# A strip-wise attention and FFN stage: the second FFN product moved half a strip later, softmax sums taken by ScalarE

## The chip, the cores and the metric

The program runs on one core of a Trainium2 chip. The metric is the device time of one launch in microseconds (us): the median over runs of the whole program, lower is better. The engines are TensorE (PE; its weight loads are PEld), VectorE (DVE), ScalarE (ACT), GpSimd (POOL) and SyncE (SP, which starts the DMAs). Each runs its own instruction list in order, and they meet only at semaphores.

## The reference

`x` is (4, 128, 64, 64). A group normalisation is followed by three layers, each added to its input; what concerns us is the first two, which one stage computes together.

```python
# layer 0: local attention, 8 heads of 16 channels, window 7 x 7
q = einsum('bchw,oc->bohw', x, Wq);  k, v = the same of the padded x
kh, kw = split(unfold(k), 2);  kp = concat([kh + rel_h, kw + rel_w])
scores = (qg * kp).sum(axis=2);  attn = softmax(scores, axis=-1)    # 49 keys per pixel
out = einsum('bghwn,bgchwn->bgchw', attn, vp)
# layer 1, on tokens of 128 channels
attn = quantum_attn(x, theta)            # running product of cos(x + theta) in groups of 8
x1 = layernorm(x + attn) * gamma1 + beta1
qq = cos(phi) * cos(x1[..., :8])
h = relu(qq @ w1.T + b1)                 # 2048 wide
out = layernorm(x1 + h @ w2.T + b2) * gamma2 + beta2
# layer 2: a spectral (FFT) convolution over 4096 tokens, one of four variants weighted in
```

## The kernel before, in words

The program is a row of stages: preparation, token weights, `strips` (layers 0 and 1), and then four spectral stages for layer 2. Only `strips` and one line of the token weights are touched.

`strips` cuts the four images into 32 strips of 8 rows (512 tokens, four pairs of 8 x 8 patches). The work of one strip is a pipeline over four steps: in step i, the strip i is in attention (`att`), i-1 in the middle part of the FFN block (`mid`: first normalisation, cosines, second normalisation, the vector of 8), i-2 in the wide product (`ffn`), i-3 in the end (`fin`: last normalisations and stores). Each engine has a `*_step(i)` function, written out by hand, that puts these parts in order; steps 0 to 2 are unrolled, 3 to 30 are a loop, the last ones unrolled again. What we call a strip below is one such step, from its first L489 product to the next one.

A step begins with the projections (`pe_project`): the scores' queries L489 into psH and L494 into psT, values L504 into the four banks psS, a turn of the vector of 8 (L582) and of the residual (L513, into psT). `act_copies` copies them out of PSUM. Then come ten sub-steps u. For u = 0 to 7 one eighth of the attention is done: TensorE makes scores (L529) into psS, VectorE adds the mask and takes the row minimum of the negated scores (`dve_max`, L758), ScalarE takes the exponential of four heads (`act_exp`, L663), TensorE transposes the result in two halves (`pe_turn`, L545) through the one bank psT, ScalarE copies the first half out (`act_pt`, L669) and VectorE the second (`dve_pt`, L765), and two sub-steps later TensorE multiplies by the values (`pe_values`, L560) into psO. V has a 17th column of ones per head, so each head's 17th output column is the softmax sum; `dve_out` (L770 to L777) divides by it after every second sub-step.

Between these, `pe_hidden` (L595) makes 128 of the 2048 hidden units at a time in psH, and `act_relu` (L689) copies them to h; each of the 16 waits for the one before. `pe_output` (L605) multiplies hidden tile f by w2 and sums all 16 into psF: in sub-steps 3 to 9, f = 0 to 15, all in the step of its own strip. `dve_fin1` reads psF at the start of the next step, and `pe_back` (L571) later uses the same bank for a transposition back, which `act_tt` copies. VectorE's parts of `mid` and `fin` stand between its attention parts: `fin1` to `fin3` ahead of u = 0, `mid1` at u = 0 to `mid6` at u = 8. ScalarE's two sines (`act_sin`) come after u = 4 and u = 7; Sin and Exp need different activation tables, so each sine is led and followed by a table load. `pe_keys` (L478) makes the next strip's keys at u = 9. SP's `sp_load` and `sp_store` move a strip in and two results out, in turn on one queue; POOL makes windows and keeps three copies of the residual (L450).

Of the kernel before, what the change touches and what calls it, by code (L numbers as in the profile page):

```python
# [17 lines left out]
P = 128  # L18
# [283 lines left out]
def load_token_weights(nc, tok, theta, w1, b1, w2, b2, g1, be1, g2, be2, ident, identb):  # L302


    with ExitStack() as ctx:
# [38 lines left out]
        def _(v):  # L344
# [33 lines left out]
def strips(nc, pers, tok, xn_strips, u_dram, t_dram):  # L378
# [4 lines left out]
    with ExitStack() as ctx:  # L383
# [15 lines left out]
        V = sb("st_V", [HALF, 2 * 2 * NPAIR, HEADS, HC + 1])  # L399
        Sm = [sb(f"st_Sm{s}", [P, 4, KEYS]) for s in range(2)]  # L400
        Pr = [sb(f"st_Pr{s}", [P, 4, KEYS]) for s in range(2)]
        nmax = [sb(f"st_nmax{s}", [P, 4]) for s in range(2)]
        rden = sb("st_rden", [P, HEADS])
# [15 lines left out]
        cell, one_cell = sb("st_cell", [P, 1]), sb("st_one", [P, 1])  # L419
# [6 lines left out]

        names = ("one win_ready strip_in k_ready q_ready v_ready xt_ready k_copied q_copied v_copied xt_copied "
# [54 lines left out]
        def pe_project(pe, i, ffn):  # L482
# [8 lines left out]
            mm.then_inc(S["q_ready"], 1)  # L491
# [57 lines left out]
        def pe_values(pe, i, u):  # L549
# [6 lines left out]
            for j in range(4):  # L556
                g = 4 * s + j
                for q in range(2):
                    for hf in range(2):
                        mm = pe.matmul(psO[64 * q:64 * q + 64, (HC + 1) * g:(HC + 1) * (g + 1)],  # L560
                                       PT[s][:, 2 * j + hf, 64 * q:64 * q + 64],
                                       V[:, 2 * (2 * r + q) + hf, g, :],
                                       start=(hf == 0), stop=(hf == 1))
            mm.then_inc(S["pv_done"], 1)

        def pe_back(pe, k):


            pe.wait_ge(S["t_ready"], k + 1)
            for r in range(NPAIR):  # L570
                mm = pe.transpose(psF[:, r * P:(r + 1) * P], tfin[:, r, :], pers["ident"][:])  # L571
            mm.then_inc(S["tt_ready"], 1)
# [25 lines left out]
        def pe_output(pe, k, f):  # L598

            if f == 0:  # L600

                wait(pe, "tt_copied", k)
# [4 lines left out]
            if f == FT - 1:  # L607
                mm.then_inc(S["ffn_done"], 1)

        def pe_step(pe, i, att=True, mid=True, ffn=True, fin=True, more=True):  # L610
            if att:
                pe_project(pe, i, ffn)
            elif ffn:
                pe_qt(pe, i - 2, False)
            for u in range(10):
# [6 lines left out]
                if fin and u == 1:  # L622
                    pe_back(pe, i - 3)
                if ffn and u >= 3:
                    if u == 3:
                        pe_output(pe, i - 2, 0)
                        pe_output(pe, i - 2, 1)
                    pe_output(pe, i - 2, 2 * (u - 2))
# [4 lines left out]
                if ffn and u >= 3:  # L633
                    pe_output(pe, i - 2, 2 * (u - 2) + 1)
                if more and u == 9:
                    pe_keys(pe, i + 1)
                if att and u >= 2:
                    pe_values(pe, i, u - 2)


        def act_copies(act, i):
# [15 lines left out]
        def act_exp(act, i, u):  # L657
            s = u % 2
# [12 lines left out]
        def act_sin(act, k, n):  # L671
            act.wait_ge(S["sin_in"], 2 * k + n + 1)
            if n == 0:
                act.activation(c[:], arg[:], ACT.Sin, bias=pers["halfpi"][:, 0:1]).then_inc(S["sin_out"], 1)
            else:
                act.activation(fq[:, 2], fq[:, 1], ACT.Sin, bias=pers["halfpi"][:, 0:1]).then_inc(S["sin_out"], 1)

        def act_tt(act, k):
# [4 lines left out]
                     psF[:].rearrange("p (r y x) -> p r y x", y=PQ, x=PQ)).then_inc(S["tt_copied"], 1)  # L683

        def act_relu(act, k, u, n):
            act.wait_ge(S["h_ready"], FT * k + 2 * u + n + 1)
            if u == 0 and n == 0:
                wait(act, "ffn_done", k)
            act.activation(h[:, 2 * u + n, :], psH[:], ACT.Relu).then_inc(S[("relu_even", "relu_odd")[n]], 1)  # L689

        def act_step(act, i, att=True, mid=True, ffn=True, fin=True, more=True):
            if att:
                act_copies(act, i)
            for u in range(9):
# [4 lines left out]
                if fin and u == 1:  # L699
                    act_tt(act, i - 3)  # L700
# [4 lines left out]
                if mid and u == 4:  # L705
                    act_sin(act, i - 1, 0)
                if mid and u == 7:
                    act_sin(act, i - 1, 1)

# [57 lines left out]
        def dve_out(v, ch, i, r):  # L767
            po = psO[:, 0:HEADS * (HC + 1)].rearrange("p (g c) -> p g c", c=HC + 1)
            v.wait_ge(S["pv_done"], 8 * i + 2 * r + 2)
            ch.link(v.reciprocal(rden[:], po[:, :, HC]))  # L770
            v.tensor_tensor(at[:].rearrange("p (g c) -> p g c", c=HC), po[:, :, 0:HC],
# [31 lines left out]
        def dve_mid4b(v, ch, k):  # L803
            norm_apply(v, ch, arg, x1, mvm, vm)

        def dve_mid5(v, ch, k):
            ch.link(v.tensor_tensor(x1[:], x1[:], rows("g1"), ALU.mult))
            ch.link(v.tensor_tensor(x1[:], x1[:], rows("be1"), ALU.add))
            ch.link(v.tensor_copy(fq[:, 0], x1[:, :, 0:NQB]))
# [17 lines left out]
        def dve_fin1(v, k):  # L827
            v.wait_ge(S["ffn_done"], k + 1)
# [5 lines left out]
        def dve_keep_x1b(v, k):  # L834
            v.tensor_tensor(x1b[:], x1[:], rows("b2"), ALU.add).then_inc(S["x1b_kept"], 1)
            v.wait_ge(S["x1b_kept"], k + 1)

# [26 lines left out]
        def dve_step(v, i, att=True, mid=True, ffn=True, fin=True, more=True):  # L864
# [4 lines left out]
            if fin:  # L869
                dve_fin1(v, i - 3)  # L870
            if ffn:
                dve_keep_x1b(v, i - 2)
            if fin:
                dve_fin2(v, fch, i - 3)
                dve_fin2b(v, fch, i - 3)
                dve_fin3(v, fch, i - 3)
            if ffn:
                dve_qt(v, i - 2)
            for u in range(10):
# [4 lines left out]

                if mid and u == 0:
# [1036 lines left out]
```

## Time and profile before

| | |
|---|---|
| median of 3 runs (lowest, highest) | 4736.29 us (4734.28, 4743.96) |
| the profiled execution's own time | 4746.1 us |
| its span, first to last instruction | 4744.3 us |
| TensorE, VectorE, ScalarE, GpSimd busy | 80%, 64%, 47%, 9% of the span |
| mean granted TensorE clock | 0.84 of full |
| a strip is loaded (`sp_load`), from issue to landing | 4.6 us |
| one POOL copy of the residual (L450) | 1.05 us |

Busy time of TensorE is modelled: its records follow one another and overlap at their ends, so prices of TensorE work below are taken from one group's start to the next group's start. The granted clock has two levels, 1.0 (2.4 GHz) and 0.5 (1.2 GHz); a mean between them tells how a stretch is shared. Times on a row of the timeline count from the start of the span.

### The profile page before, as it was taken

What the parts mean: (1) busy time and instruction counts of PE and PEld (TensorE: products, weight loads), DVE (VectorE), ACT (ScalarE), POOL (GpSimd) and SP (SyncE); (2) the same over time, 40 slices, a digit from 0 to 9 for tenths busy, and PEclk for the clock granted to TensorE, in tenths of its full rate; (3) what the DMA queues carried; (4) which work ended last, traced back from release to release, by engine and by line L of the source; (5) the groups of instructions that cost most, each with busy time, mean ns of one, the idle gap of its engine ahead of it and who ended that gap; (6) DMA issues with size and microseconds to landing.
All of it is one profiled execution on the core that took longest, in us unless ns stands there. A gap on an engine that the chain in (4) does not pass through costs nothing. (4 is left out here: it accounts for less than half of the span.)

```text
span 4744.3 us, 146679 instructions
## 1 busy us (share of the span) xinstructions
PE 3794.0 (80%) x60297; PEld 2846.2 (60%) x60297; DVE 3013.5 (64%) x9868; ACT 2251.3 (47%) x4104; POOL 438.4 (9%) x645
## 2 busy tenths in 40 slices
PE   0798898989999898899986323499999989979856
PEld 0566676767677676677764311277777667757631
DVE  4367677676767767676676352377777767767631
ACT  0245444454544545444452111277777767757521
POOL 1000101001010000101000110011111111111100
PEclk9678888888888888888887556699999999999875
DMA  7100000000000000000000436623333343342459
GB/s 273 38 14 17 18 16 19 21 16 18 16 18 16 21 19 16 18 16 18 16 16 11 96 91 174 169 65 74 76 76 76 73 90 68 71 92 70 87 145 257
DMA packets 262337, 296.48 MB, mean 62 GB/s; under 512 B 129917, under 2 KB 196109, under 8 KB 256325
## 3 DMA queue, kind: packets, MB, share of 16 engines
q1 hardware_dynamic: 261777, 289.42, 24.0%
q8 instruction: 333, 5.46, 0.5%
q14 instruction: 195, 1.60, 0.1%
q0 software_dynamic: 32, 0.00, 0.0%
HBM read 155.85 MB, written 133.52 MB: 61 GB/s over the span
## 5 line engine op out<-in xcount | busy, mean ns | idle before, releaser
L1718 DVE COPY cm_W<-cm_ring 128x512 f32<-128x512 f32 x1472 | 956.5, 692 | 292.9 <-PE cm_ring L1587 280.5
L1677 ACT COPY cm_W<-cm_ring 128x512 f32<-128x512 f32 x1472 | 934.2, 700 | 328.1 <-PE cm_ring L1587 326.8
L1607 PE MATMUL cm_Zp<-cm_W,cm_X 128*16 128x128 f32 x23552 | 817.7, 275 | 25.8 <-issue 25.1
L1607 PEld LDWEIGHTS cm_Zp<-cm_W,cm_X 128*16 128x16 f32 x23552 | 583.3, 97 | 129.0 <-issue 46.4
L605 PE MATMUL st_psF<-k_w2T,st_h 128*128 128x128 f32 x4096 | 626.5, 306 | 0.0
L605 PEld LDWEIGHTS st_psF<-k_w2T,st_h 128*128 128x128 f32 x4096 | 551.5, 212 | 83.2 <-issue 82.4
L545 PE MATMUL st_psT<-k_ident,st_Pr 128*98 128x128 f32 x2048 | 401.6, 329 | 211.2 <-ACT st_Pr L663 118.5
L1587 PE MATMUL cm_ring<-cm_V,cm_M 54*128 54x128 f16 x11776 | 510.4, 220 | 67.6 <-DMA cm_M<-mrows 42.6
L663 ACT ACTIVATE st_Pr<-st_Sm,st_nmax 128x196 f32<-128x196 f32 x1024 | 384.8, 447 | 251.2 <-DVE st_nmax L758 250.5
L1587 PEld LDWEIGHTS cm_ring<-cm_V,cm_M 54*128 54x128 f16 x11776 | 347.5, 95 | 256.4 <-issue 209.0
L545 PEld LDWEIGHTS st_psT<-k_ident,st_Pr 128*98 128x98 f32 x2048 | 260.3, 150 | 336.1 <-ACT st_Pr L663 164.8
L765 DVE COPY st_PT<-st_psT 98x512 f32<-98x512 f32 x256 | 176.5, 689 | 323.9 <-PE st_psT L545 323.8
L689 ACT ACTIVATE st_h<-st_psH 128x512 f32<-128x512 f32 x512 | 301.9, 590 | 116.2 <-PE st_psH L595 116.2
L758 DVE CUSTOM_DVE_ANT_0 st_Sm<-st_psS,k_mask 128x196 f32<-128x196 f32 x1024 | 308.4, 357 | 62.9 <-PE st_psS L529 33.0
L560 PEld LDWEIGHTS st_psO<-st_V,st_PT 98*64 98x64 f32 x8192 | 298.0, 151 | 61.0 <-issue 40.5
L560 PE MATMUL st_psO<-st_V,st_PT 98*64 98x17 f32 x8192 | 323.6, 221 | 0.0
L669 ACT COPY st_PT<-st_psT 98x512 f32<-98x512 f32 x256 | 148.9, 582 | 299.3 <-PE st_psT L545 299.3
L645 ACT COPY st_Q<-st_psH 128x512 f32<-128x512 f32 x32 | 18.8, 586 | 542.7 <-PE st_psH L489 542.7
L595 PE MATMUL st_psH<-k_qT,k_w1s 54*128 54x512 bf16 x512 | 229.3, 448 | 46.6 <-ACT st_h L689 27.6
L450 POOL TENSOR_TENSOR st_t0m<-st_t,st_one 128x512 f32<-128x512 f32 x32 | 33.6, 1049 | 1813.3 <-DVE st_t L777 1813.3
L1743 POOL TENSOR_SCALAR cm_X<-cm_X 128x512 f32<-128x512 f32 x46 | 68.6, 1491 | 1300.9 <-DVE cm_X L1699 1300.9
L504 PE MATMUL st_psS<-k_wv,st_xwin 128*98 128x128 f32 x1024 | 185.5, 366 | 0.0
(292 smaller groups left out, 4432.6 us busy)
## 6 DMA issues: line engine op xcount, KB each, us to landing
st_strip<-xn_strips SPq DMA_DIRECT2D x32, 746.0 KB, 4.6
cm_Y<-y_bins SPq DMA_DIRECT2D x46, 512.0 KB, 4.1
zd<-cm_Zs SPq DMA_DIRECT2D x184, 128.0 KB, 4.0
cm_Zt<-zd SPq DMA_DIRECT2D x46, 512.0 KB, 3.7
yinv<-cm_Yi SPq DMA_DIRECT2D x46, 512.0 KB, 3.1
xn_strips<-pr_xpad SPq DMA_DIRECT2D x32, 490.0 KB, 9.9
cm_M<-mrows SPq DMA_DIRECT2D x48, 288.0 KB
y_bins<-fw_y SPq DMA_DIRECT2D x32, 384.0 KB
```

The lines of the kernel that those rows point to most:

```text
L504: mm = pe.matmul(psS[w // 4][0:HALF, (w % 4) * P:(w % 4 + 1) * P], xwin[:, p, HALF * hf:HALF * hf + HALF], pers["wv"][:], start=True, stop ...
L545: mm = pe.transpose(psT[0:HALF, (2 * n + hf) * P:(2 * n + hf + 1) * P], Pr[u % 2][:, 2 * part + n, HALF * hf:HALF * hf + HALF], pers["iden ...
L560: mm = pe.matmul(psO[64 * q:64 * q + 64, (HC + 1) * g:(HC + 1) * (g + 1)], PT[s][:, 2 * j + hf, 64 * q:64 * q + 64], V[:, 2 * (2 * r + q) ...
L595: pe.matmul(psH[:], tok["w1s"][:, P * f:P * f + P], tok["qT"][:], start=True, stop=True)\
L605: mm = pe.matmul(psF[:, r * P:(r + 1) * P], h[:, f, r * P:(r + 1) * P], tok["w2T"][:, f, :], start=(f == 0 and r == 0), stop=(f == FT - 1) ...
L663: ins = act.activation(Pr[s][:, j, :], Sm[s][:, j, :], ACT.Exp, scale=-1.0, bias=nmax[s][:, j:j + 1])
L689: act.activation(h[:, 2 * u + n, :], psH[:], ACT.Relu).then_inc(S[("relu_even", "relu_odd")[n]], 1)
L758: ins = v.tensor_tensor_reduce(Sm[s][:, j, :], psS[j][:, 0:KEYS], pers["mask"][:], -1.0, 3.0e38, ALU.add, ALU.min, nmax[s][:, j:j + 1])
L1587: mm = pe.matmul(ring[n][:, h, P * s:P * s + P], M[r][rows, ECH // 2 * i + s, :], V[unit % 2][rows, r, :], start=(s == 0), stop=False, ski ...
L1607: mm = pe.matmul(Zp[32 * j:32 * j + 16, s // 4, P * (s % 4):P * (s % 4) + P], X[unit % 2][:, n, r, 1 - w:3 - w].rearrange("d v s b -> d (v ...
L1677: act.copy(w_part(r, 2 * k + n, 1), ring[n][:, 1, :].rearrange("d (s c) -> d c s", c=2 * BINS))\
L1718: v.tensor_copy(w_part(r, 2 * k + n, 0), ring[n][:, 0, :].rearrange("d (s c) -> d c s", c=2 * BINS))\
```

## The change

- `pe_output` of a strip is cut in two. f = 0 to 7 stay in the strip's own step, at u = 4 to 8 (one or two each). f = 8 to 12 go into the next step's projections, between the L489 products, and f = 13 to 15 into its u = 0, 1, 2. Every product now raises `ffn_done`; `act_relu` waits for the old value of the tile that it overwrites.
- `fin1` moves from the head of VectorE's step to u = 3, and the rest of `fin` to u = 5 to 9. `pe_back` moves to the end of the step and into psT; `act_tt` follows it.
- `mid1`, `mid1b`, `mid2` move to the head of VectorE's step, ahead of u = 0, the others to u = 0, 1, 2, 4, 6. The first sine moves ahead of u = 0 on ScalarE, the second after u = 5. A tiny Sin ahead of each and a tiny Exp behind it make the table loads happen there, and not at the next use.
- The exponentials of `act_exp` also sum along their row into `den` (`accum_out`); `dve_out` takes its reciprocal from `den` before it waits for the product, V loses its column of ones, the products of L560 have 16 columns for 17. `act_exp` gets a wait on `out_read`, as `den` has two buffers.
- beta1 is folded into b2 once, ahead of the loop; the normalised tile stays in `n0`, and only 8 columns get beta1 for the vector of 8. The step 3 is unrolled too, and the loop runs from 4.

```diff
-        def pe_project(pe, i, ffn):
+        def pe_project(pe, i, ffn, fin):
             for m in range(16):
                 mm = pe.matmul(qb[:, m], pers["LB"][:, m, :], ...)
-            mm.then_inc(S["q_ready"], 1)
+                if fin and m % 4 == 3:
+                    if m == 15:
+                        mm.then_inc(S["q_ready"], 1)
+                    pe_output(pe, i - 3, 8 + m // 4)
+            if fin:
+                pe_output(pe, i - 3, 12)
+                wait(pe, "tt_copied", i - 3)
 ...
-        def pe_back(pe, k):
+        def pe_back(pe, k, att):
             pe.wait_ge(S["t_ready"], k + 1)
+            if att:
+                pe.wait_ge(S["pt_dve"], 8 * (k + 4))
 ...
+        OUT_EARLY = {4: (0,), 5: (1, 2), 6: (3, 4), 7: (5,), 8: (6, 7)}
+        OUT_LATE = {0: (13,), 1: (14,), 2: (15,)}
 ...
-                wait(pe, "tt_copied", k)
+                wait(pe, "ffn_read", k)
 ...
         def act_exp(act, i, u):
+            if s == 0:
+                wait(act, "out_read", 4 * i + r - 1)
             for j in range(4):
-                ins = act.activation(Pr[s][:, j, :], Sm[s][:, j, :], ACT.Exp, scale=-1.0, bias=nmax[s][:, j:j + 1])
+                ins = act.activation(Pr[s][:, j, :], Sm[s][:, j, :], ACT.Exp, scale=-1.0, bias=nmax[s][:, j:j + 1],
+                                     accum_out=den[r % 2][:, 4 * s + j:4 * s + j + 1])
 ...
         def act_sin(act, k, n):
+            act.activation(act_cell[:, 2 * n:2 * n + 1], pers["halfpi"][:], ACT.Sin)
             act.wait_ge(S["sin_in"], 2 * k + n + 1)
 ...
+            act.activation(act_cell[:, 2 * n + 1:2 * n + 2], pers["halfpi"][:], ACT.Exp)
 ...
             if att:
                 act_copies(act, i)
+            if mid:
+                act_sin(act, i - 1, 0)
             for u in range(9):
 ...
-                if mid and u == 4:
-                    act_sin(act, i - 1, 0)
-                if mid and u == 7:
+                if mid and u == SIN_AT:          # SIN_AT = 5
                     act_sin(act, i - 1, 1)
+            if fin:
+                act_tt(act, i - 3)
 ...
         def dve_out(v, ch, i, r):
-            v.wait_ge(S["pv_done"], 8 * i + 2 * r + 2)
-            ch.link(v.reciprocal(rden[:], po[:, :, HC]))
+            ch.link(v.reciprocal(rden[:], den[r % 2][:]))
+            v.wait_ge(S["pv_done"], 8 * i + 2 * r + 2)
 ...
# VectorE's step after: mid1 mid1b mid2 | qt | then, after max(u) and pt(u-1):
# u0 mid3   u1 mid4   u2 mid4b   u3 fin1 keep_x1b out0   u4 mid5 keep_x1   u5 out1 fin2
# u6 mid6 fin2b   u7 out2 fin3   u8 fin4   u9 keys out3 fin4b fin5
# before:   fin1 x1b fin2 fin2b fin3 | qt | u0 mid1  u2 mid1b fin4  u3 fin4b out0 fin5  u4 mid2
# u5 mid3 out1  u6 mid4 mid4b  u7 mid5 out2  u8 mid6  u9 keys out3
```

## Rows read from the trace of the kernel before

**Rows 1.** Stretches, one strip each: length, busy us by engine, PEclk, DMA share, GB/s.
```profile
344.23:413.51 69.28, 61.16 (x695) 47.31 (x692) 52.88 (x244) 35.13 (x70) 6.21 (x12) 0.93 0.07 21
1013.65:1088.93 75.28, 67.65 (x695) 52.68 (x692) 52.74 (x244) 35.18 (x70) 6.20 (x12) 0.84 0.06 18
1088.93:1163.91 74.98, 67.71 (x696) 52.46 (x693) 52.65 (x244) 35.35 (x70) 6.21 (x12) 0.84 0.06 18
```

**Rows 2.** Stretches of the third of these strips, and the last stretch of the first.
```profile
1093.10:1099.90 6.80, 6.80 (x34) 6.80 (x34) 6.11 (x29) 2.06 (x4) 0.00 (x0) 0.50 0.36 114
...
1106.80:1123.80 17.00, 16.59 (x113) 11.32 (x114) 8.15 (x46) 9.93 (x23) 1.02 (x1) 0.50 0.00 0
1123.80:1163.91 40.11, 35.97 (x460) 27.63 (x459) 31.34 (x135) 18.13 (x35) 0.00 (x0) 1.00 0.05 13
...
366.10:413.51 47.41, 42.28 (x539) 32.26 (x537) 38.38 (x179) 23.56 (x48) 0.00 (x0) 1.00 0.05 13
```

**Rows 3.** Timeline of TensorE in the third strip: start, us, instructions, idle before.
```profile
1088.93 3.77 PE L489 MATMUL st_psH<-st_strip,k_LB 128*128 128x32 f32 x32
...
1102.19 0.60 PE L529 MATMUL st_psS<-st_K,st_Q 32*64 32x196 f32 x16
...
1107.06 1.09 PE L545 MATMUL st_psT<-k_ident,st_Pr 128*98 128x128 f32 x4 [2.30 <-ACT st_Pr L663]
...
1119.55 4.97 PE L605 MATMUL st_psF<-k_w2T,st_h 128*128 128x128 f32 x24
```

**Rows 4.** Line 605 alone, a stretch of the first strip: PE, PEld, PEclk, DMA, GB/s.
```profile
359.20:366.10 6.90, 0.00 (x0) 0.00 (x0) 0.51 0.01 2
```

**Rows 5.** Timeline of TensorE, first strip of rows 1, all at clock 1.0.
```profile
375.20 1.13 PE L560 MATMUL st_psO<-st_V,st_PT 98*64 98x17 f32 x32
376.26 0.60 PE L529 MATMUL st_psS<-st_K,st_Q 32*64 32x196 f32 x16
376.79 0.64 PE L545 MATMUL st_psT<-k_ident,st_Pr 128*98 128x128 f32 x4
377.37 0.39 PE L595 MATMUL st_psH<-k_qT,k_w1s 54*128 54x512 bf16 x1
377.68 1.16 PE L605 MATMUL st_psF<-k_w2T,st_h 128*128 128x128 f32 x8
...
407.18 2.05 PE L605 MATMUL st_psF<-k_w2T,st_h 128*128 128x128 f32 x16
409.07 3.46 PE L478 MATMUL st_psS<-st_strip,k_wk 128*128 128x490 f32 x8
412.45 1.13 PE L560 MATMUL st_psO<-st_V,st_PT 98*64 98x17 f32 x32
```

**Rows 6.** Timeline of ScalarE, second strip of rows 1.
```profile
1028.92 1.28 ACT L663 ACT_TABLE_LOAD   x1 [0.47 <-DVE st_nmax L758]
1030.22 1.51 ACT L663 ACTIVATE st_Pr<-st_Sm,st_nmax 128x196 f32<-128x196 f32 x4
```

**Rows 7.** Lines of ScalarE in the third strip: count, busy us, mean ns.
```profile
L689 ACT ACTIVATE st_h<-st_psH 128x512 f32<-128x512 f32 x16 | 9.4, 589 | 2.3 <-PE st_psH L595 2.3
...
L674 ACT ACTIVATE st_c<-st_arg,k_halfpi 128x512 f32<-128x512 f32 x1 | 0.7, 721 | 0.7 <-DVE st_arg L734 0.7
```

**Rows 8.** The program's one summing exponential: minimum, median, maximum ns, and start.
```profile
L1213 ACT ACTIVATE sp_e<-sp_z,sp_zs x1: 297/297/297, 2618.3 to 2618.3; 128x4 f32<-128x4 f32 x1
L1213 ACT ACTIVATION_READ_ACCUMULATOR sp_e<-sp_z,sp_zs x1: 186/186/186, 2618.5 to 2618.5; 128x1 f32 x1
```

**Rows 9.** Timeline of VectorE in the second strip.
```profile
1039.22 0.16 DVE L292 TENSOR_SCALAR st_vm<-st_mvm 128x4 f32<-128x4 f32 x1
...
1042.82 0.88 DVE L714 BATCH_NORM_STATS2 st_stf<-st_tfin 128x6 f32<-128x128 f32 x4
...
1044.30 0.36 DVE L758 CUSTOM_DVE_ANT_0 st_Sm<-st_psS,k_mask 128x196 f32<-128x196 f32 x1
...
1045.44 0.68 DVE L765 COPY st_PT<-st_psT 98x512 f32<-98x512 f32 x1
```

More of the change, by code:

```diff
@@ L402, in strips @@
         nmax = [sb(f"st_nmax{s}", [P, 4]) for s in range(2)]
+        den = [sb(f"st_den{s}", [P, HEADS]) for s in range(2)]
         rden = sb("st_rden", [P, HEADS])
@@ L621, in pe_step @@
                     pe_hidden(pe, i - 2, u, 0)
[L622 to L628, printed above, removed]
+                if fin:
+                    for f in OUT_LATE.get(u, ()):
+                        pe_output(pe, i - 3, f)
+                if ffn:
+                    for f in OUT_EARLY.get(u, ())[0:1]:
+                        pe_output(pe, i - 2, f)
                 if att and 1 <= u <= 8:
@@ L632, in pe_step @@
                     pe_hidden(pe, i - 2, u, 1)
-                if ffn and u >= 3:
-                    pe_output(pe, i - 2, 2 * (u - 2) + 1)
+                if ffn:
+                    for f in OUT_EARLY.get(u, ())[1:]:
+                        pe_output(pe, i - 2, f)
                 if more and u == 9:
@@ L638, in pe_step @@
                     pe_values(pe, i, u - 2)
+            if fin:
+                pe_back(pe, i - 3, att)
         def act_copies(act, i):
@@ L827, in dve_fin1 @@
         def dve_fin1(v, k):
[L828 removed]
+            v.wait_ge(S["ffn_done"], FT * (k + 1))
             wait(v, "u_ready", k)
@@ L908, in dve_step @@
-                if fin and u == 2:
-                    dve_fin4(v, fch, i - 3)
-                if fin and u == 3:
-                    dve_fin5(v, fch, i - 3)
+                if u == 3:
+                    if fin:
+                        dve_fin1(v, i - 3)
+                    if ffn:
+                        dve_keep_x1b(v, i - 2)
+                    if att:
+                        dve_out(v, ach, i, 0)
+                if u == 4 and mid:
+                    dve_mid5(v, mch, i - 1)
+                    dve_keep_x1(v, mch, i - 1)
@@ new lines, in dve_step @@
+                if u == 5:
+                    if att:
+                        dve_out(v, ach, i, 1)
+                    if fin:
+                        dve_fin2(v, fch, i - 3)
+                if u == 6:
+                    if mid:
+                        dve_mid6(v, mch, i - 1)
+                    if fin:
+                        dve_fin2b(v, fch, i - 3)
+                if u == 7:
+                    if att:
+                        dve_out(v, ach, i, 2)
+                    if fin:
+                        dve_fin3(v, fch, i - 3)
@@ L912, in dve_step @@
+                if u == 8 and fin:
+                    dve_fin4(v, fch, i - 3)
+                if u == 9:
+                    if more:
+                        dve_keys(v, i + 1)
+                    if att:
+                        dve_out(v, ach, i, 3)
+                    if fin:
+                        dve_fin4b(v, fch, i - 3)
+                        dve_fin5(v, fch, i - 3)
             assert (not att or ach.n == ATT_LINKS) and (not mid or mch.n == MID_LINKS) and \
@@ L948, in run @@
             step(eng, 2, fin=False)
-            with eng.Fori(3, NSTRIP - 1) as i:
+            step(eng, 3)
+            with eng.Fori(4, NSTRIP - 1) as i:
                 step(eng, i)
@@ L971, in _ @@
         def _(pe):
-            pe.wait_ge(S["one"], 2)
             pe_keys(pe, 0)
```

93 lines of the change are left out of this document (40 added, 53 removed).

## The prediction

> **What bounds the kernel now.** I read the shares by engine, then one strip after another, then stretches of a strip with the granted clock, then the order inside a strip. The stage's strips, but for the first four (32 - 4 = 28), take 75.0 to 75.3 us, 75.1 as the mean of the two shown, and TensorE is busy in 67.7 of 75.0 us of one, VectorE in 52.7 and ScalarE in 35.3 [rows 1]. So TensorE's order and clock set the strip, and its clock is the larger half of what is lost: the same work took 69.28 us in the one early strip that stood at 0.93 of the clock, against 74.98 and 75.28 us at 0.84 [rows 1]. In the steady strip the lower level (1.2 GHz) holds for 6.8 us, from the end of the L489 products, and for 17.0 us, from the 2.3 us in which TensorE waits for the first exponential [rows 2, 3]. It came back at 1123.8 us, behind three L605 products in a row that began at 1119.55, and the 40.1 us that follow, with L605 in every sub-step, stand at 1.0 [rows 2, 3]. The early strip had 1.0 from 366.1 us to its end, 47.4 us, so about 10 us of the lower level (its mean of 0.93 says 69.28 x 0.07 x 2 = 9.7); the steady one has 23.8. Price of the lower level: (74.98 - 69.28) / (23.8 - 9.7) = 0.40 us per us.
>
> **The change, step by step.** Durations on TensorE at 1.0, start to start [rows 5]: scores 0.53, half a turn 0.58 (0.55 taken, some followers start earlier), hidden 0.31, one L605 product 0.95 (two in a row 1.89), values 1.06, keys 3.38. I lay out one strip after the change at 1.0, from its first L489 product, and add the clock at the end.
>
> (a) Projections. L489 is 3.60 (16 products of two records each) [rows 3]. Five L605 products, moved in between: 5 x 0.95 = 4.8. L494 and L504 at L489's pace per record (0.113): 16 records 1.8, 32 records 3.6. With the last copy of V (0.6) the first scores start at 14.4; now they start at 13.3 [rows 3], with L494 and L504 mostly at the lower level. So five products cost 1.1 us here, if the clock stays.
>
> (b) To the first turn. ScalarE copies the residual (0.6, to 15.3), then has the first sine with both loads: 1.28 + 0.2 + 0.72 + 1.28 + 0.2, about 3.6 [rows 6, 7], a relu 0.5, the exponentials. Four of these take 1.51 [rows 6]; the sums add four reads. One read is 0.19, starting 0.1 before its exponential ends [rows 8]; whether the next exponential may start under it no row shows. Bounds: 0 and 4 x 0.19 = 0.75 per sub-step; I take 0.4, the middle, as the row shows an overlap on one side only. The first turn is at 21.3; now 18.1 [rows 3]. Meanwhile TensorE does one L605 product and waits 3 us for the first relu and 1 us for the exponential.
>
> (c) u = 1 and 2, TensorE's own pace: (0.55 + 0.32 + 0.95 + 0.55 + 0.32 + 0.53), a wait of 0.4 for the second exponentials, the same again with values 1.06: scores of u = 3 end at 29.2.
>
> (d) u = 3 hangs on VectorE: after the copy of u = 2 (28.0) `mid4b` takes 3.6, the minimum 1.14 [rows 9], the exponentials 1.9: turn at 34.8. (e) u = 4 and 5 at TensorE's pace with three L605 products: 4.3 + 5.2, to 44.3.
>
> (f) The second sine (3.3 with its loads) follows the exponentials and a relu (44.3), so ScalarE's copy and the half turn behind it are at 48.1. VectorE, 0.7 copy, `mid6` 2.0, `fin2b` 3.6, minimum 1.1, ends at 56.2 (0.7, 3.6 and 1.1 as in [rows 9]; `mid6` is a dozen small instructions, 0.16 each as the first of these rows). Exponentials 1.9: last turn at 58.2. (g) 0.55 + 0.95 + 0.55 + 0.95 + 1.06 + 3.38 + 1.06 + 0.5 (back) = 9.0: the next strip starts at **67.2**.
>
> What hides the rest: the new wait in `act_exp` (for `dve_out` two rounds back) is met 1.2 us early at u = 4 and 4 us at u = 6; behind it stand the exponentials, and the turn waits for them. `ffn_read` ahead of product 0 is met at 34.2, 1.5 us early. L494 now waits for `act_tt` (0.7 into the strip, wanted at 8.4), and `pe_back` for `fin3` (60, wanted at 66.7); behind L494 stands the whole strip, behind `pe_back` the next one. VectorE's `fin4b`, `fin5` run to 5.4 in the next strip, then `mid1` to `mid2` to 14.3, and ScalarE wants `sin_in` at 16.9: 2.6 us of cover; beyond that every us is late on (b). POOL's copy that `mid1` waits for (1.05 us) ends 3 us ahead of it. SP: the stores of a strip come 5 us into the next one, ahead of the load that waits for the queries at about 10; it lands in 4.6 us and its keys are wanted at 62. V's copies keep their size: 0. L560 with 16 columns for 17: 0 to 8 x 1.06/17 = 0.5; I take 0. The folded beta1 takes one 0.69 us addition off VectorE and adds a plain copy: inside (d) and (f), 0 to -0.5. Strip 3, unrolled, only adds instructions to load: 0.
>
> (h) The clock. In (a) the stretch that now falls holds only L489; with L605 between, I take it at 1.0 throughout. But TensorE still waits: 3 + 1 us before the first turn, 1.5 in (d), 2.1 in (f), 3 before the last turn. Now a wait of 2.3 us is where the level falls [rows 2, 3]. I take it low from the first wait through one or two single L605 products (some 6 us) and from the last wait through products 6, 7 (some 4 us): about 10, as in the early strip. 10 x 0.40 = 4.0: a strip of 71.2, rounded up to **71.5** for a short fall after (d) or (f).
>
> Sum: (71.5 - 75.1) x 28 = -101. The unrolled strip 3 now has 69.28 and would have 71.5: +2. Strips 0 to 2 have no products to move, but the sums: 3 x 8 x 0.4 x half on the path = +5. Eight products less in strip 2 (-7.6) stand behind the last one (+7.6). Total -94: 4746.1 - 94 = 4652 for the profiled execution, which is 9.8 above the median: **4642**.
>
> **Rivals.**
> (1) Slower: the clock. Three L605 products in a row are what brought the level back [rows 3], and the change takes it out of u = 3 and thins it elsewhere. If single products don't bring it back, the lower level holds from the first wait to the pair of products at u = 5 (20 to 45, stretched) and again behind the last wait: 27 us, as the row of 17.0 us goes on through turns, scores and values alone. 67.2 + 27 x 0.40 = 78.0, (78.0 - 75.1) x 28 + 9 = +90; with the 24 us of now (67.2 + 9.6 - 75.1) x 28 + 9 = +57. I take +65: 4801. It decides from (75.1 - 67.2) / 0.40 = 20 us of lower level per strip. Against it: in the early strip the level, low from 359.2 us, was back at 366.1 us without one L605 product [rows 4].
> The Trainium skill (TensorE: Matmul & The Clock Gate, PE-mode transpose) says that transposes don't count as busy to the gate; the turns are what is left in u = 1 to 3, so by that rule this rival is the likelier. The row of 17.0 us, which ended behind three L605 products, agrees; the early strip, back at 1.0 with none, does not [rows 2 to 4].
> (2) No change: ScalarE. If a read costs its 0.19 and takes the overlap of the next exponential as well (0.29), a sub-step's exponentials last 2.7, and the five sub-steps that hang on them (u = 0, 1, 3, 5, 7) lose 0.75 each: 71.5 + 3.8 = 75.3, total about 4745 with a few us either way. For it: (b), (d), (f) run through ScalarE. Against it: VectorE's reads, of the same kind, cost nothing visible: 1.14 for four [rows 9].
> (3) The clock hardly falls: 67.2 to 68, total 4530 to 4550. For it: 40 us at 1.0 now with waits of 1 us. Against: the waits of 3 us.
>
> **How the numbers follow.** Forecast 0.43, its own range 4590 to 4700; rival 1 0.27, rival 2 0.18, rival 3 0.09, the rest anything. 0.2%, 9.5 us, is about what a measurement here can tell from no change; of rival 2, 0.10 lies within it, with 0.03 of the rest. Faster: 0.43 + 0.09 + 0.08 of rival 2 = 0.60; within 0.13; slower 0.27. The range from 4570 to 4800 holds the forecast, rival 2 and half of rival 1.
>
> **What would show it.** Strips of about 71.5 us; L489 to the first scores at 14 to 15 us at clock 1.0 with five L605 groups inside; the first turn at 21 to 22; 1.9 us for four exponentials with their reads; waits of TensorE before the first and last turn; about 10 us at 0.5 per strip. A strip with over 20 us at 0.5 makes it wrong by rival 1; four exponentials over 2.5 us, by rival 2; a first turn after 23 because `sin_in` is late, by VectorE's cover in the step head.

## The result: 0.9% slower, and the profile after

The changed kernel takes 4778.38 us (median of 5 runs, 4772.78 to 4795.87) against 4737.11 for the kernel before on the same chip: 1.0086 of its time, 95% interval 1.0064 to 1.0109. I had forecast 4642. The profiled execution has a span of 4776.7 us, 32.4 more than before. Of these the strips from the fifth to the 31st carry 27 x (75.79 - 75.08) = 19.2, the way from the start of the last strip to the next stage 10.5 (7.6 were forecast, for the products that now stand behind it), the first four strips 1.3, the other stages 1.4.

A steady strip of the changed kernel (called "after" below), and the same strip cut where the granted clock changes (length, busy us of PE, PEld, DVE, ACT, POOL, granted clock, DMA share, GB/s); they answer to [rows 1, 2]:

```profile
1177.68:1252.79 75.11, 64.96 (x695) 50.37 (x694) 53.69 (x244) 38.93 (x106) 6.64 (x12) 0.86 0.05 18
1177.68:1195.80 18.12, 14.91 (x146) 14.14 (x144) 13.65 (x54) 6.46 (x11) 1.04 (x1) 1.00 0.22 72
1195.80:1206.00 10.20, 9.87 (x61) 6.04 (x62) 7.40 (x33) 8.19 (x24) 3.52 (x9) 0.50 0.00 0
1206.00:1216.20 10.20, 7.84 (x124) 5.37 (x124) 8.56 (x46) 6.39 (x22) 0.00 (x0) 1.00 0.00 1
1216.20:1219.60 3.40, 3.33 (x13) 2.54 (x14) 1.73 (x12) 2.59 (x9) 0.00 (x0) 0.50 0.00 0
1219.60:1240.10 20.50, 17.41 (x253) 13.06 (x251) 15.40 (x82) 13.20 (x38) 0.00 (x0) 1.00 0.00 0
1240.10:1246.90 6.80, 5.71 (x32) 5.44 (x33) 4.29 (x15) 2.11 (x8) 2.08 (x2) 0.50 0.00 0
```

The projections now stand at 1.00, as forecast; in the kernel before 6.8 of their us were at 0.50. But the lower level comes three times in this strip, 20.4 us in all, where I had put about 10. Each time it comes with a wait of TensorE (its timeline: start, us, instructions, in brackets the wait ahead of it and who ended it; L623 is L605 of before, L558 is L545), to be held against [rows 3]:

```profile
1191.99 0.60 PE L542 MATMUL st_psS<-st_K,st_Q 32*64 32x196 f32 x16
1196.13 0.60 PE L613 MATMUL st_psH<-k_qT,k_w1s 54*128 54x512 bf16 x1 [3.54 <-DVE k_qT L851]
1196.67 2.07 PE L623 MATMUL st_psF<-k_w2T,st_h 128*128 128x128 f32 x8
...
1200.10 1.09 PE L558 MATMUL st_psT<-k_ident,st_Pr 128*98 128x128 f32 x4
...
1216.27 1.09 PE L558 MATMUL st_psT<-k_ident,st_Pr 128*98 128x128 f32 x4 [1.31 <-ACT st_Pr L688]
...
1231.10 0.64 PE L558 MATMUL st_psT<-k_ident,st_Pr 128*98 128x128 f32 x4 [1.52 <-ACT st_PT L695]
...
1241.19 1.09 PE L558 MATMUL st_psT<-k_ident,st_Pr 128*98 128x128 f32 x4 [2.66 <-ACT st_Pr L688]
```

Not every wait brings a fall: in the 18 strips that have the third of these waits (1.30 to 1.54 us) the level stays at 1.00 there, while the shorter one of 1.31 us has a fall.

Over the 27 strips the level is low for 17.1 us (5 strips), 20.5 (13), 27.3 (1) or 30.7 (8), 23.1 in the mean; the kernel before had 23.9 in each. A line through these 27 strips is 68.2 us + 0.33 us for each us at 0.50; no strip has less than 17.1 us, so the 68.2 is an estimate beyond what was measured. At full clock that is one us more than my 67.2, and with my 10 us it is 71.5, the strip I forecast; with 23.1 it is the 75.8 measured.

The long first wait was not where I had it. VectorE's own timeline of the head of this strip:

```profile
1178.43 1.02 DVE L294 TENSOR_SCALAR st_vf<-st_vf 128x4 int32<-128x4 int32 x1
...
1183.17 0.69 DVE L890 SCALAR_TENSOR_TENSOR st_uhl<-st_y,st_uhl 128x512 f16<-128x512 f32 x1
1186.13 0.87 DVE L741 BATCH_NORM_STATS2 st_stm<-st_t0m 128x6 f32<-128x128 f32 x4 [2.27 <-issue]
...
1195.06 0.43 DVE L761 TENSOR_SCALAR st_arg<-st_turns 128x512 f32<-128x512 f32 x1
1195.40 0.68 DVE L851 CAST k_qT<-st_psH 54x512 bf16<-54x512 f32 x1
```

`mid2` ends 17.8 us into the strip and not at 14.3, and `dve_qt`, queued behind it, lets the first hidden product wait 3.54 us. Between the last operation of a strip and the first of the next VectorE pauses 2.27 us ("issue": the trace shows nothing that it waits for).

ScalarE's exponentials with their reads, the first turn's four:

```profile
1198.14 0.45 ACT L688 ACTIVATE st_Pr<-st_Sm,st_nmax 128x196 f32<-128x196 f32 x1
1198.49 0.19 ACT L688 ACTIVATION_READ_ACCUMULATOR st_Pr<-st_Sm,st_nmax 128x1 f32 x1
1198.58 0.45 ACT L688 ACTIVATE st_Pr<-st_Sm,st_nmax 128x196 f32<-128x196 f32 x1
...
1199.82 0.19 ACT L688 ACTIVATION_READ_ACCUMULATOR st_Pr<-st_Sm,st_nmax 128x1 f32 x1
```

From the first to the end of the last read it is 1.87 us (1.9 forecast; 1.51 without reads in [rows 6]): a read costs 0.09 and not its 0.19, since it starts under its exponential and the next one starts under it.

### The profile page after: what moved, and what is told of

It reads as the page before. It is cut to its first block and busy times, and to the rows that moved or that the text cites. A ratio compares the mean times of both kernels' runs of the same rounds, so it can differ in the third digit from the quotient of the medians.

```text
span 4776.7 us, 148395 instructions
## 1 busy us (share of the span) xinstructions
PE 3770.3 (79%) x60297; PEld 2818.8 (59%) x60297; DVE 3040.8 (64%) x9857; ACT 2374.2 (50%) x5260; POOL 450.5 (9%) x644
## 3 DMA queue, kind: packets, MB, share of 16 engines
q1 hardware_dynamic: 261777, 289.42, 23.9%
## 5 line engine op out<-in xcount | busy, mean ns | idle before, releaser
L1644 PE MATMUL cm_Zp<-cm_W,cm_X 128*16 128x128 f32 x23552 | 819.4, 276 | 24.7 <-issue 23.8
L623 PE MATMUL st_psF<-k_w2T,st_h 128*128 128x128 f32 x4096 | 716.2, 332 | 0.0
L623 PEld LDWEIGHTS st_psF<-k_w2T,st_h 128*128 128x128 f32 x4096 | 627.5, 235 | 89.9 <-issue 89.6
L558 PE MATMUL st_psT<-k_ident,st_Pr 128*98 128x128 f32 x2048 | 417.5, 340 | 174.1 <-ACT st_Pr L688 123.7
L688 ACT ACTIVATE st_Pr<-st_Sm,st_nmax 128x196 f32<-128x196 f32 x1024 | 454.8, 447 | 193.0 <-DVE st_nmax L785 191.4
L558 PEld LDWEIGHTS st_psT<-k_ident,st_Pr 128*98 128x98 f32 x2048 | 279.3, 158 | 290.1 <-ACT st_Pr L688 161.2
L613 PE MATMUL st_psH<-k_qT,k_w1s 54*128 54x512 bf16 x512 | 241.0, 471 | 127.6 <-DVE k_qT L851 106.0
L573 PE MATMUL st_psO<-st_V,st_PT 98*64 98x16 f32 x8192 | 316.7, 219 | 0.0
L542 PE MATMUL st_psS<-st_K,st_Q 32*64 32x196 f32 x4096 | 180.5, 414 | 24.1 <-DVE st_nmax L785 23.4
L613 PEld LDWEIGHTS st_psH<-k_qT,k_w1s 54*128 54x128 bf16 x512 | 48.8, 95 | 252.3 <-DVE k_qT L851 117.1
L688 ACT ACTIVATION_READ_ACCUMULATOR st_Pr<-st_Sm,st_nmax 128x1 f32 x1024 | 193.1, 189 | 0.0
```

What stands on the lines that cost most here:

```text
L542: mm = pe.matmul(psS[j][64 * q:64 * q + 64, 0:KEYS], Q[s][32 * j:32 * j + 32, 2 * r + q, :], K[s][32 * j:32 * j + 32, :, col:col + PK], st ...
L558: mm = pe.transpose(psT[0:HALF, (2 * n + hf) * P:(2 * n + hf + 1) * P], Pr[u % 2][:, 2 * part + n, HALF * hf:HALF * hf + HALF], pers["iden ...
L573: mm = pe.matmul(psO[64 * q:64 * q + 64, HC * g:HC * g + HC], PT[s][:, 2 * j + hf, 64 * q:64 * q + 64], V[:, 2 * (2 * r + q) + hf, HC * g: ...
L613: pe.matmul(psH[:], tok["w1s"][:, P * f:P * f + P], tok["qT"][:], start=True, stop=True)\
L623: mm = pe.matmul(psF[:, r * P:(r + 1) * P], h[:, f, r * P:(r + 1) * P], tok["w2T"][:, f, :], start=(f == 0 and r == 0), stop=(f == FT - 1) ...
L1644: mm = pe.matmul(Zp[32 * j:32 * j + 16, s // 4, P * (s % 4):P * (s % 4) + P], X[unit % 2][:, n, r, 1 - w:3 - w].rearrange("d v s b -> d (v ...
```

## The experiments

Two theories. Theory 1: the waits of TensorE let its clock fall, and the strip pays 0.33 to 0.40 us for each us at the lower level. Theory 2: the chain of VectorE and ScalarE sets the strip, and the clock only shows the waits. Ratios are to the kernel before on the same chip; the strip is the mean of the 27 steady ones in us, and "low" the us of it at 0.50, summed from the granted clock in each trace. Both are from one profiled execution of each kernel; the six executions of "no reads" spread by 1% (4662 to 4709 us), and the profiled one, 4662.79, is among its fastest.

| kernel | ratio to before (95%) | strip | low |
|---|---|---|---|
| before | 1 | 75.08 | 23.9 |
| after | 1.0086 (1.0064 to 1.0109) | 75.79 | 23.1 |
| products in all waits | 0.9790 (0.9774 to 0.9806) | 72.02 | 7.3 |
| products in the first wait | 0.9946 (0.9930 to 0.9962) | 74.08 | 14.5 |
| products in the later waits | 0.9834 (0.9814 to 0.9855) | 72.41 | 12.9 |
| no reads | 0.9868 (0.9839 to 0.9898) | 72.28 | 18.7 |
| queries copied first | 1.0203 (1.0186 to 1.0221) | 78.32 | 30.1 |
| VectorE's loop of 3 strips | 1.0081 (1.0065 to 1.0098) | 76.05 | 27.8 |
| before, products in the first wait | 0.9853 (0.9837 to 0.9868) | 73.44 | 17.2 |
| before, reads alone | 0.9944 (0.9925 to 0.9962) | 73.70 | 18.7 |
| products, no reads | 0.9588 (0.9571 to 0.9605) | 68.27 | 0.4 |
| ... all loops of 3 strips | 0.9659 (0.9636 to 0.9681) | 69.81 | 5.6 |
| ... sine later | 0.9826 (0.9808 to 0.9843) | 71.70 | 7.6 |
| ... VectorE's loop of 9 strips | 0.9522 (0.9505 to 0.9539) | 67.19 | 2.0 |

**Products in TensorE's waits.** `psT` is free while TensorE waits, so products of two constant tables go there and are overwritten unread (code shortened):

```diff
+        FILL_AT = {0: 3, 4: 1, 7: 1, 8: 2}     # sub-step: products
+        def pe_fill(pe, i, u):
+            if u > 1: pe.wait_ge(S["pt_dve"], 8 * i + u - 1)
+            else: pe.wait_ge(S["xt_copied"], i + 1)
+            for _ in range(FILL_AT[u]):
+                for r in range(NPAIR):
+                    pe.matmul(psT[:, r * P:(r + 1) * P], tok["w2T"][:, 0, :], tok["w2T"][:, 1, :], start=True, stop=True)
 ...
                 if att and u < 8:
                     pe_scores(pe, i, u)
+                if att and u in FILL_AT:
+                    pe_fill(pe, i, u)
```

> The changed kernel, with products of two constant tables (overwritten before anything reads them) put into TensorE's waits of each strip: three at the first hidden product, one each ahead of the turns of the fourth and seventh sub-steps, two ahead of the last turn. Theory 1 (TensorE's waits let its clock fall, and each us at 1.2 GHz costs a strip 0.33 to 0.40 us): the 23.1 us at the granted clock of 0.50 per strip fall below 10, the strip goes from 75.8 to 71 to 72 us, the run from 4778 to about 4660. Theory 2 (the chain of VectorE and ScalarE sets the strip, the clock only follows from the waits): the clock rises just the same, but the strip stays within 75 to 76.5 us and the run within 4760 to 4800.

Measured: 0.9790, a strip of 72.0 with 7.3 us low. Work that computes nothing takes 3% off the run. The head of a strip (TensorE's timeline; L636 is the added product):

```profile
1071.51 2.94 PE L636 MATMUL st_psT<-k_w2T 128*128 128x128 f32 x24
1074.81 0.39 PE L615 MATMUL st_psH<-k_qT,k_w1s 54*128 54x512 bf16 x1 [0.36 <-DVE k_qT L865]
1075.13 1.16 PE L625 MATMUL st_psF<-k_w2T,st_h 128*128 128x128 f32 x8
```

The queries come no earlier, but what follows them runs at 0.39 and 1.16 us for the 0.60 and 2.07 of after. Theory 1's ranges hold (low, strip and run), theory 2's strip of 75 to 76.5 us does not come. The two halves of the edit:

```diff
-        FILL_AT = {0: 3, 4: 1, 7: 1, 8: 2}
+        FILL_AT = {0: 3}                        # first wait alone
+        FILL_AT = {4: 1, 7: 1, 8: 2}            # later waits alone
```

> The changed kernel with the three products in the wait of the first hidden product alone. Theory 1 (the clock falls behind each wait by itself; the wait at 15 to 18.4 us, which was not foreseen, brings the first fall): the 10.2 us at 0.50 from 18.1 us on go, those from 38.5 and 62.4 us on (10.2 us in most strips) stay; 10 to 14 us at 0.50 and 71.5 to 73 us per strip, 4660 to 4705. Theory 2 (a fall that is kept off in one place comes in another): 17 to 24 us at 0.50, 4730 to 4790.

> The changed kernel with the products in the later waits alone (one each ahead of the turns of the fourth and seventh sub-steps, two ahead of the last turn). Theory 1: the fall from 18.1 to 28.3 us stays, the later ones go; about 10 us at 0.50, 71.5 to 72.5 us per strip, 4660 to 4690. Theory 2: 17 to 24 us at 0.50, 4730 to 4790.

The first alone takes the fall at 18.1 us out of every steady strip but one (there 21.5 to 28.3), but in some strips the level falls at another place, and the later falls grow. Two strips, windows as above:

```profile
988.91:1065.97 77.06, 69.30 (x718) 54.50 (x717) 53.50 (x244) 39.15 (x106) 6.68 (x12) 0.84 0.05 17
1065.97:1138.49 72.52, 63.65 (x719) 50.23 (x717) 53.65 (x244) 38.82 (x106) 6.63 (x12) 0.93 0.06 18
```

Seventeen of the 27 strips have 6.8 or 10.2 us low, as theory 1 said, and ten have 20.5 to 27.3, as theory 2 of this run said (in eight of them a short fall at 23.5 and a long one from 37 to 51 us): the mean strip of 74.1 lies above my 73, and the run, 4715.6 us, between the two ranges. The later waits alone came out near what theory 1 expected (72.4 us, the upper end, with 12.9 us low for about 10). So work in a wait takes the fall out of that place, and the lower level is what the strip pays for; but a fall can come at another wait in its place, and how long it lasts varies.

**Without the reads.** The denominators from the ones column as before, and with them the slices of V and psO and ScalarE's exponentials without the wait on `out_read`; all else as in the changed kernel (code shortened):

```diff
-    V = sb("st_V", [HALF, 2 * 2 * NPAIR, P])
+    V = sb("st_V", [HALF, 2 * 2 * NPAIR, HEADS, HC + 1])      # last column 1.0
...
-    wait(act, "out_read", 4 * i + r - 1)
-    ins = act.activation(Pr[s][:, j, :], ..., bias=nmax[s][:, j:j + 1], accum_out=den[r % 2][...])
+    ins = act.activation(Pr[s][:, j, :], ..., bias=nmax[s][:, j:j + 1])
...
-    ch.link(v.reciprocal(rden[:], den[r % 2][:]))
+    ch.link(v.reciprocal(rden[:], po[:, :, HC]))               # po: psO in groups of 17
```

> The changed kernel with the denominators taken as before, from a column of ones beside the values, so without the accumulator reads of the exponentials. As predicted (0.37 us of ScalarE for each sub-step, on the path at the first turn and where the fourth and last turn wait for the exponentials): 0.4 to 1.2 us per strip less, 4740 to 4765. If ScalarE is what bounds the strip now: about 8 times 0.37, 3 us per strip less, about 4690. If the reads lie in slack: 4770 to 4785.

Measured: 0.9868. The rotation alone makes the kernel 1.3% faster, and the reads take 2.2% away (1.0086 / 0.9868 = 1.022): 3.5 us per strip, where I had expected about one. The dropped wait is not the cause: in the trace of after no exponential of a steady strip waits for `out_read`. The two strips below, of after and of this kernel, have the lower level at the same places (18.2, 35.3, 62.6 and 17.9, 35.0, 62.3 us, 17.1 us in all), so they show the reads alone:

```profile
1481.33:1554.45 73.12, 63.66 (x695) 49.06 (x693) 53.72 (x244) 38.93 (x106) 6.69 (x12) 0.88 0.06 18
```
```profile
1139.24:1211.01 71.77, 63.74 (x695) 49.12 (x694) 53.92 (x244) 36.04 (x74) 7.08 (x12) 0.88 0.06 19
```

1.35 us. The turns that hang on exponentials, first those of after, then those without reads:

```profile
1503.66 1.09 PE L558 MATMUL st_psT<-k_ident,st_Pr 128*98 128x128 f32 x4
...
1518.52 1.09 PE L558 MATMUL st_psT<-k_ident,st_Pr 128*98 128x128 f32 x4 [0.95 <-ACT st_Pr L688]
...
1543.93 1.09 PE L558 MATMUL st_psT<-k_ident,st_Pr 128*98 128x128 f32 x4 [2.67 <-ACT st_Pr L688]
```
```profile
1161.28 1.09 PE L558 MATMUL st_psT<-k_ident,st_Pr 128*98 128x128 f32 x4
...
1175.69 1.09 PE L558 MATMUL st_psT<-k_ident,st_Pr 128*98 128x128 f32 x4 [0.58 <-ACT st_Pr L686]
...
1200.51 0.64 PE L558 MATMUL st_psT<-k_ident,st_Pr 128*98 128x128 f32 x4 [2.45 <-ACT st_Pr L686]
```

From each strip's start the first turn comes at 22.33 and 22.04, the fourth at 37.19 and 36.45, the last at 62.60 and 61.27: 0.3 us up to the first, 0.4 more up to the fourth, 0.6 more up to the last. Most of the other 2.2 us goes with the clock: after has 23.1 us low for 18.7, and 4.4 x 0.36 (the slope of this kernel's strips) = 1.6. Some 0.6 us stays open; a us at the lower level does not cost the same everywhere (strips of after with 17.1 us low take 73.1 to 73.7, those with 20.5 take 75.1 to 75.3).

**Reads alone, in the kernel before.** The sums go to a tile that nobody reads (code shortened):

```diff
-    ins = act.activation(Pr[s][:, j, :], ..., bias=nmax[s][:, j:j + 1])
+    ins = act.activation(Pr[s][:, j, :], ..., bias=nmax[s][:, j:j + 1], accum_out=den[u // 2 % 2][...])
```

> The kernel before with the accumulating exponentials alone: their sums go to a tile that nobody reads, the column of ones stays. As I had it (0.37 us of ScalarE per sub-step, felt only where the turns wait for exponentials, here at the first turn and little later): 0.4 to 0.8 us per strip, 4750 to 4765. If the chain from maxima through exponentials to the turns sets each sub-step: 8 times 0.37 is 3 us per strip, 4820. If they lie in slack: 4735 to 4745.

Measured: 0.9944, faster with 1024 instructions more. Two of its strips:

```profile
944.21:1019.51 75.30, 67.09 (x695) 51.74 (x693) 52.67 (x244) 38.31 (x102) 6.21 (x12) 0.84 0.05 18
1019.51:1091.30 71.79, 62.73 (x696) 48.76 (x693) 52.62 (x244) 38.09 (x102) 6.21 (x12) 0.90 0.06 19
```

Eight strips have 23.9 us low, with a second fall of 17 us, and take 75.3 to 75.5; the strips of before whose second fall is as long take 74.8 to 75.0: the reads cost some 0.4 us. Four strips have 27.3 us low and take 77.5. But in 15 strips the second fall ends at 23.5 us, some 10 us sooner, and these take 71.8. Why the level comes back sooner there stays open. The run's total says nothing of the reads' cost; strips with equal falls do.

**The head of VectorE's step.** Two ways to end the first wait at its source, `dve_qt` ahead of `mid2`, and fewer restarts of VectorE's loop:

```diff
                 dve_mid1b(v, mch, i - 1)
-                dve_mid2(v, mch, i - 1)
             if ffn:
                 dve_qt(v, i - 2)
+            if mid:
+                dve_mid2(v, mch, i - 1)
```
```diff
-            with eng.Fori(4, NSTRIP - 1) as i:
-                step(eng, i)
+            body = 3 if step is dve_step else 1
+            with eng.Fori(4, NSTRIP - 1, body) as i:
+                for n in range(body):
+                    step(eng, i + n)
```

> The changed kernel with VectorE's copy of the transposed queries (which the first hidden product waits for) ahead of the turns of the sine's argument instead of behind them. If that copy's lateness alone lets the clock fall at 18 us into the strip: the first hidden product starts at 15 to 16 us instead of 18.4, the fall at 18.1 to 28.3 goes, a strip loses 2 to 4 us and the run comes to 4670 to 4720. If the whole head of VectorE's step is late (sine, first maxima), the wait only moves to the first turn: the strip changes by less than 0.7 us, the run stays at 4760 to 4795.

> The changed kernel with three strips in the body of VectorE's loop; the other engines' loops stay as they are. If VectorE's pause of 2.3 us ahead of the strip's first operation is its loop's restart and is what made the copy of the transposed queries late: in two strips of three the pause goes, the first hidden product comes 2 us earlier (16.4 us) and its wait is about 1.5 us; if the clock then holds there, these strips come to 71 to 72 us and the run to about 4690 to 4720; if it falls just the same, they lose only the 2 us of the wait (73 us, 4735). If the pause is not the restart: 4765 to 4795.

Both do what they should to the queries, and neither helps (1.0203; 1.0081). The first run lies outside both of its ranges; the second lies in the one that I had given for a pause that is not the restart, though VectorE's timeline shows that it is: the pause stands in only eight strips, every third. TensorE's hidden products in one strip of the first kernel, then of the second:

```profile
1140.97 0.39 PE L613 MATMUL st_psH<-k_qT,k_w1s 54*128 54x512 bf16 x1 [0.49 <-DVE k_qT L851]
1147.16 0.61 PE L613 MATMUL st_psH<-k_qT,k_w1s 54*128 54x512 bf16 x1 [4.72 <-ACT st_h L716]
```
```profile
1192.39 0.39 PE L613 MATMUL st_psH<-k_qT,k_w1s 54*128 54x512 bf16 x1 [0.46 <-DVE k_qT L851]
1196.21 0.60 PE L613 MATMUL st_psH<-k_qT,k_w1s 54*128 54x512 bf16 x1 [2.35 <-ACT st_h L716]
```

The wait only moves one product on: the second hidden product needs the first relu, which ScalarE has behind the sine's block. The fall stays (18.2 to 28.5 us in most strips with the queries first). That this kernel is 1.2% slower than after (1.0203 / 1.0086) goes with the middle fall, 13.7 us in nearly every strip: 24 of its 27 strips have 30.7 us low and take 78.3 to 78.6 us; the eight of after with 30.7 us take as much (seven 78.3 to 78.5, one 77.3).

**The kernel before with products in its first wait** (2.3 us, [rows 3]), `FILL_AT = {1: 3}`:

> The kernel before, with three products of constant tables in TensorE's wait ahead of the first turn (2.3 us in the strip shown). Theory 1: the wait is what keeps the clock down through the first four sub-steps; the 24 us at 0.50 per strip fall to 7 to 10 (those of the projections stay), the strip goes from 75.1 to about 69.5 and the run from 4737 to about 4590. Theory 2 (other engines set the strip): the products cost what of their 3.3 us goes past the wait, 0 to 1 us per strip, 4737 to 4765.

Measured: 0.9853, half of what theory 1 gave: 17.2 us low, in turn 13.7 and 20.5. The fall that began at 18 us goes, but another comes, at 24.7 to 31.5 us in one strip and at 41.2 to 54.8 in the next, and the 6.8 us in the projections stay. The second of these is not new: ten of the 27 strips of before have a fall from 41.9 to 55.6 us. Ahead of the first one TensorE has waited only 0.88 and 0.35 us, and it waits as long in the strips of the other kind, without a fall there: at which wait the level falls, the runs don't settle.

**Both causes taken away.** Products and no reads, with `FILL_AT` as in the first experiment:

> Both at once on the changed kernel: the products in TensorE's waits, and the denominators from the column of ones. Theory 1 (waits that lower the clock, and accumulator reads, are two causes): the strips without the reads follow 65.6 us + 0.36 per us at 0.50; with the 7.3 us at 0.50 that were left with the products this is 68.2 us, 0.7 more for the products themselves: 68 to 69.5 us per strip, 4560 to 4600 in all. Theory 2 (the reads cost mostly because they lengthen TensorE's waits and so the time at 1.2 GHz): with the clock up they are worth little, the strip stays at 71 to 72 us and the run at 4630 to 4655.

Measured: 0.9588, a strip of 68.27 us, within theory 1's 68 to 69.5 (the run, 4555 us, just below its range), 24 of 27 with no fall at all:

```profile
1094.87:1163.28 68.41, 63.38 (x750) 50.74 (x749) 54.02 (x244) 35.65 (x74) 7.12 (x12) 1.00 0.06 19
```

On top of it the sine's place, and the loop. For the first, `mid2` goes behind the first maxima, `mid3` into u = 1, and the first sine to the end of u = 0 (code shortened):

```diff
-        FILL_AT = {0: 3, 4: 1, 7: 1, 8: 2}
+        FILL_AT = {1: 2, 4: 1, 7: 1, 8: 2}
...
-            if mid:
-                act_sin(act, i - 1, 0)
             for u in range(9):
...
+                if mid and u == 0:
+                    act_sin(act, i - 1, 0)
...
-                dve_mid2(v, mch, i - 1)
...
                     dve_max(v, i, u)
+                if u == 0 and mid:
+                    dve_mid2(v, mch, i - 1)
...
-                if u == 0 and mid:
+                if u == 1 and mid:
                     dve_mid3(v, mch, i - 1)
```

> The same as the products with the column of ones, but VectorE takes the copy of the transposed queries and the first maxima ahead of the turns of the sine's argument, and ScalarE the first exponentials ahead of the sine (the two products of the first wait stand ahead of the first turn). If the place of the sine's block at the head of the strip is the flaw: the first turn comes at 17 to 18 us instead of 20 to 21, and 2 to 3.5 us of it stay: 4490 to 4540. If VectorE, which then has the turns and the chain of the sine between the first turns, is the next bound: the gain is given back by the fourth sub-step and the run is within 15 us of the one with the sine first.

Measured: 0.9826, worse than either range. The first turn does come earlier (19.0 us for 21.5), but ScalarE's copy of it (L706) now stands behind the sine's block; TensorE waits 89.9 us for these copies in the stage against 42.0 with the sine first, and the level falls at 32.6 us in most strips.

> The same, with three strips in the body of each engine's loop in place of one, so that 18 of the 26 restarts of the loop go. If VectorE's pause of 2.3 us between its last operation of a strip and the first of the next is the restart and is what makes the first hidden product, the sine and the first turn late: it goes in two strips of three, the first turn comes 1.5 to 2.3 us earlier there, 18 times that is 27 to 41 us less than the run with one strip in the body. If the pause is something else or the first turn waits for other work, the two agree within 10 us; if the longer body itself has to be fetched, it is slower.

Three successive strips with three in every body (windows), and TensorE's first products of the middle one (its timeline):

```profile
746.49:815.35 68.86, 63.36 (x750) 50.69 (x749) 56.04 (x254) 36.14 (x75) 7.76 (x13) 1.00 0.07 21
815.35:891.69 76.34, 73.07 (x748) 60.64 (x749) 51.32 (x234) 34.97 (x73) 5.21 (x11) 0.87 0.06 19
891.69:958.07 66.38, 63.19 (x751) 50.76 (x749) 53.76 (x244) 35.56 (x74) 6.87 (x12) 1.00 0.07 21
```
```profile
815.35 1.71 PE L496 MATMUL st_psH<-st_strip,k_LB 128*128 128x32 f32 x8 [2.67 <-issue]
```

Away from a restart a strip takes 66.4 us, 1.9 less. But TensorE's loop, which shows no wait there with one strip in its body, now waits 2.67 us, and the level is low for the next 20 us. So VectorE's body alone was made longer (`body = 9` in the diff above):

> The products with the column of ones, and nine strips in the body of VectorE's loop alone. With three strips in all bodies the strips behind no restart came to 66.4 us, and those around TensorE's restart to 68.9 and 76.3. If VectorE's restart is the 1.9 us and TensorE's loop of one strip restarts without a pause: 66.4 us in 24 of 27 strips, 4505 to 4525. If the 1.9 us came from ScalarE's or TensorE's longer body: 4545 to 4565, as with one strip in each.

Measured: 0.9522, the fastest of all: 66.0 to 66.5 us in ten of the eleven strips without a fall, 67.4 to 67.9 in 15 of the 16 with one of 3.4 us; the two others, 68.0 and 69.5, are those in which VectorE's loop restarts. So 1.1 of the 1.9 us come out in the mean strip. The run lies in the range of the first case, but not by its 24 strips of 66.4 us: most of the rest went to falls that I had not expected.

## Why the prediction was wrong

Right: step (a), 14.3 us to the first scores at clock 1.0, for 14.4. The exponentials with their reads, 1.87 us for 1.9. TensorE's waits ahead of the fourth turn, the half turn behind the second sine and the last turn, 1.31, 1.52 and 2.66 us for 1.5, 2.1 and 3. The terms of the strip came near, 68.2 us at full clock for 67.2 (an estimate, see above) and 0.33 us per us low for 0.40; that the two misses offset each other is luck.

Wrong, and enough for the sign: step (h), "I take it low from the first wait through one or two single L605 products (some 6 us) and from the last wait through products 6, 7 (some 4 us): about 10". Measured, in most strips: 10.2 behind the first wait, 6.8 behind the last, and behind the wait of (d), which I had rounded away, 3.4 or 6.8 in 18 strips and 13.7 in nine: 23.1 in the mean. I had taken the 10 from one early strip, while the steady ones of before all have 23.9. A bound stood in the same text, rival 1's 20 us, from which the change loses. Its formula with 23.1 us gives (67.2 + 23.1 x 0.40 - 75.1) x 28 + 9 = 46 us; 41 were measured.

One reading under step (h) and rival 1 was wrong too, that three L605 products in a row are what brought the level back. In ten of the 27 steady strips of before, the second of [rows 1] among them, it is back after 3.4 us, ahead of the strip's first L605 product (at 1041.30), and falls again where such products stand in every sub-step:

```profile
1031.70:1035.10 3.40, 3.32 (x13) 2.28 (x13) 0.00 (x0) 2.16 (x6) 0.83 (x1) 0.50 0.00 0
1035.10:1055.60 20.50, 18.35 (x247) 13.42 (x247) 17.43 (x83) 11.74 (x28) 0.00 (x0) 1.00 0.02 5
1055.60:1069.20 13.60, 12.66 (x87) 9.34 (x86) 7.93 (x35) 8.05 (x16) 0.00 (x0) 0.50 0.10 31
```

So rival 1 was near in its number, but its mechanism came at most in part. In the strip shown above the level is back behind single products, at 28.3, 41.9 and 69.3 us, and falls anew at a later wait; in nine strips the middle fall does go on past a single product, to 50 or 52 us. That the waits without work are behind the falls is shown by the products put into them, which take most of the falls away; why a fall lasts 3.4 us in one strip and 13.7 in another stays open. (The Trainium skill, TensorE: Matmul & The Clock Gate, PE-mode transpose, would not count the turns as work; no run here takes them out, so that stays open.)

Wrong in (b): the cover of VectorE's head. Its 2.6 us are eaten by the 2.27 us pause at the loop's restart (the kernel before had one too, 2.7 to 3.1 us, ahead of work that nobody waited for), by a pause of 0.9 inside `mid1b` (with VectorE's loop of three strips it stands only in the eight strips behind a restart), and by L294 with 1.02 us for 0.16. The sign I named for it, a first turn after 23, came nearly (22.4 for 21.3). With the pause alone gone the run is no faster, as the strip then waits for ScalarE's block; 1.1 us per strip come out of it once the reads are gone and products stand in the waits.

Right in place and size at equal clock, wrong in what follows from it: the reads. I had them at the first, the fourth and the last turn, 0.4 each, 1.2 in all; the two strips with equal falls show 1.35. But with the reads the strip also has 4.4 us more at the lower level, and together they cost 3.5 us per strip. Rival 2 had the engine, but not the price (0.29 a read, measured 0.09). Without the reads the forecast strip would have been 71.5 - 1.2 = 70.3 us; 72.3 were measured, and the run is 1.3% faster.

## What to carry to other kernels

Where an engine's clock depends on its work, a wait can cost its own length and a slow stretch behind it: count the waits that a new order leaves, and price the falls by the typical strip of the trace and bound them by the longest one, not by the kindest strip. Judge a small edit by strips with equal falls, since its total may be set by when the clock comes back. Products that compute nothing, put where TensorE waits, took 3% off this run (1.0086 to 0.9790), more than the rotation's 1.3%.

## What I had not expected of the hardware

- Strips of the same code have falls of several lengths: behind the same wait of the changed kernel (1.31 us) 3.4 us or 13.7. A later wait of 1.52 us, in the strips with the short fall, has none.
- A restart of VectorE's loop pauses it 2.27 us in the strip shown (2.2 to 2.6 in all) with one strip in the body; TensorE's shows no wait with one strip and 2.67 us with three (2.5 to 2.8).
- While POOL's copy of `t0m` runs (1.04 us), VectorE's L294 on 128x4 integers takes 1.02 us, against 0.16 for the same line later in the strip.
